# Joining a tile's sums and features on Pool in the count stage of a graph kernel

### Which function is being tuned?

```python
msg = node_feats[src] + edge_feats
agg_sum = segment_sum(msg, dst, num_segments=N)
deg = segment_sum(ones, dst, num_segments=N)
agg_mean = agg_sum / maximum(deg, 1.0)[:, None]
```

### What does the change do?

The two adds and the scaling of a tile move from VectorE to Pool, as a function `joins` that Pool calls in its loop behind `load_targets`, for the tile two back. VectorE keeps `degree_of`, the degree's maximum with 1 and its reciprocal, behind group 3. Pool scales by a broadcast column. A new semaphore, `rdeg_made`, tells Pool that the reciprocal is there.

```diff
@@ gpsimd
             pool.wait_ge(q.rel_made, i + 1)
             load_targets(pool, s, b, A, i, odd, q)
+            joins(i - 2, odd)
+
+        def joins(i, odd):
+
+            stage, h = (b.stagef0, b.stagef1)[odd], b.stageh
+            pool.wait_ge(q.sums_staged, i + 2)
+            nc.gpsimd.tensor_tensor(h[:, 0:D], h[:, 0:D], h[:, D:2 * D], ALU.add).then_inc(q.pool_own, 1)
+            pool.wait_ge(q.feats_staged, i + 2)
+            pool.wait_ge(q.pool_own, 2 * i + 1)
+            nc.gpsimd.tensor_tensor(stage[:, :], stage[:, :], h[:, 0:D], ALU.add).then_inc(q.pool_own, 1)
+            pool.wait_ge(q.rdeg_made, i + 1)
+            pool.wait_ge(q.pool_own, 2 * i + 2)
+            nc.gpsimd.tensor_tensor(stage[:, :], stage[:, :], b.rdeg[:, 1:2].broadcast_to([T, D]),
+                                    ALU.mult).then_inc(q.sums_joined, 1)
+
+        pool.sem_inc(q.sums_joined, 1)
         by_pairs(pool, load)
+        for i in (G - 2, G - 1):
+            joins(i, i % 2)
@@ vector
+        def degree_of(i):
+
+            dve.wait_ge(q.sums_staged, i + 2)
+            dve.wait_ge(q.sums_joined, i + 1)
+            nc.vector.tensor_scalar(b.rdeg[:, 0:1], b.stageh[:, 2 * D:], HSCALE, 1.0, ALU.mult,
+                                    ALU.max).then_inc(q.join_own, 1)
+            dve.wait_ge(q.join_own, i + 1)
+            nc.vector.reciprocal(b.rdeg[:, 1:2], b.rdeg[:, 0:1]).then_inc(q.rdeg_made, 1)
+
         def tile(i, odd, pair, joins=True):
             for g in range(NG):
                 group(i, odd, g)
@@
-                if joins and g == 2:
-                    join_sums(nc, s, b, dve, i - 2, q)
                 if joins and g == 3:
-                    join_features(nc, s, b, dve, i - 2, odd, q)
-                if joins and g == 4:
-                    mean_of(nc, s, b, dve, i - 2, odd, q)
+                    degree_of(i - 2)
@@
         for i in (G - 2, G - 1):
-            join_sums(nc, s, b, dve, i, q)
-            join_features(nc, s, b, dve, i, i % 2, q)
-            mean_of(nc, s, b, dve, i, i % 2, q)
+            degree_of(i)
```

More of the change, by code:

```diff
@@ L561, in counts_sems @@
              "feats_staged", "sums_staged", "sums_joined", "join_own", "agg_stored", "feats_in0", "feats_in1",
-             "dk_in0", "dk_in1", "rel_made", "hots_made", "feats_used", "dve_own", "pool_own")
+             "dk_in0", "dk_in1", "rel_made", "hots_made", "feats_used", "dve_own", "pool_own", "rdeg_made")
     return record(**{n: sem(n + tag) for n in names})
@@ L660, in tile @@
                     hots(i, g - 1)
-                if joins and g == 2:
-                    join_sums(nc, s, b, dve, i - 2, q)
                 if joins and g == 3:
-                    join_features(nc, s, b, dve, i - 2, odd, q)
-                if joins and g == 4:
-                    mean_of(nc, s, b, dve, i - 2, odd, q)
+                    degree_of(i - 2)
         dve.sem_inc(q.rel_made, 2)
-        dve.sem_inc(q.sums_joined, 1)
         tile(0, 0, 0, False)
```

### What does the profiler show before the change?

The page is one execution under the profiler, slowest core; times in us unless marked ns, Lnnn a source line. Parts: engine busy times, 40 slices in busy tenths (PEclk is TensorE's granted clock), DMA queues, the critical chain, the costliest instruction groups (busy, mean ns, idle before and its releaser), DMA issues. The chain is left out here.

```text
span 1013.5 us, 25970 instructions
## 1 busy us (share of the span) xinstructions
PE 876.5 (86%) x9002; PEld 572.2 (56%) x9002; DVE 681.9 (67%) x1560; ACT 310.6 (31%) x722; POOL 92.3 (9%) x182
## 2 busy tenths in 40 slices
PE   2248888888886974999999989999999999999994
PEld 1147777777776544455555565555555645655642
DVE  4869999999990256766766556667665566666653
ACT  0536767767662362111111131111111411111110
POOL 3511222212205001000000000000000000000000
PEclk9999999999996565999999999999999999999997
DMA  6344544545422010000000000000000000000001
GB/s 211 94 144 144 175 138 157 162 137 174 140 97 82 9 27 33 1 1 1 1 0 0 1 1 0 0 0 0 0 0 0 1 0 0 0 0 0 0 32 32
DMA packets 37821, 50.55 MB, mean 50 GB/s; under 512 B 19327, under 2 KB 24000, under 8 KB 37777
## 3 DMA queue, kind: packets, MB, share of 16 engines
q1 hardware_dynamic: 24927, 44.13, 13.4%
q10 hardware_dynamic: 8338, 4.39, 1.5%
q0 software_dynamic: 4512, 1.51, 1.3%
HBM read 42.62 MB, written 7.39 MB: 49 GB/s over the span
## 5 line engine op out<-in xcount | busy, mean ns | idle before, releaser
L1291 PE MATMUL ps<-C,vs 125*128 125x500 f16 (+1 forms) x2625 | 514.7, 352 | 3.0 <-DVE vs L1474 2.9
L1291 PEld LDWEIGHTS ps<-C,vs 125*128 125x128 f16 x2625 | 241.3, 98 | 245.9 <-DVE vs L1474 6.3
L1376 ACT ACTIVATE other<-ps 64x250 f32<-64x250 f32 (+1 forms) x195 | 71.5, 367 | 475.8 <-PE ps L1291 466.7
L628 DVE TENSOR_TENSOR hot<-digits,iotas 128x2560 f16<-128x2560 f16 x125 | 184.9, 1482 | 14.8 <-PE ps L695 9.0
L1404 DVE TENSOR_TENSOR sum<-ps,other 64x250 f32<-64x250 f32 (+1 forms) x195 | 79.0, 405 | 152.9 <-ACT other L1376 150.0
L695 PE MATMUL ps<-hot 128*128 128x125 f16 x1250 | 95.7, 222 | 32.1 <-DVE hot L628 31.0
L742 ACT ACTIVATE C<-ps 125x625 f32 (+1 forms) x125 | 89.8, 719 | 71.4 <-PE ps L695 68.1
L695 PEld LDWEIGHTS ps<-hot 128*128 128x128 f16 x1250 | 76.6, 99 | 44.2 <-ACT C L742 23.0
L505 ACT ACTIVATE C<-ps 125x500 f32 (+3 forms) x175 | 88.4, 539 | 13.3 <-PE ps L484 13.3
L478 PE MATMUL ps<-hs,C 125*128 125x129 f16 x625 | 70.4, 222 | 16.0 <-ACT stageh L512 15.7
L571 POOL DMA_DIRECT2D dk<-in_dst_dram x100 | 54.7, 549 | 172.3 <-issue 172.3
(11 more groups left out here) (177 smaller groups left out, 671.2 us busy)
## 6 DMA issues: line engine op xcount, KB each, us to landing
fx<-in_edge_attr_dram SPq DMA_DIRECT2D x50, 352.0 KB, 3.7
fx<-in_edge_attr_dram SPq DMA_DIRECT2D x25, 384.0 KB, 3.9
fx<-in_edge_attr_dram SPq DMA_DIRECT2D x25, 320.0 KB, 3.7
key_dram<-keyf SPq DMA_DIRECT2D x4, 512.0 KB, 8.1
key_dram<-keyf ACTq DMA_DIRECT2D x4, 512.0 KB, 7.4
dk<-in_dst_dram POOLq DMA_DIRECT2D x50, 5.5 KB, 3.3
xa<-in_x_dram SPq DMA_DIRECT2D x1, 781.2 KB
h_dram<-xca SPq DMA_DIRECT2D x1, 781.2 KB
```

The lines of the kernel that those rows point to most:

```text
L628: return nc.vector.tensor_tensor(nc_to, digit.unsqueeze(3).broadcast_to([P, blocks, 2, P, HALF]), both_iotas.unsqueeze(1).broadcast_to([P, ...
L1291: last = nc.tensor.matmul(ps[:, at:at + kn * T], source[:, k * 2 * D:(k + 1) * 2 * D], b.C[:, k * s.NP + k0 * T:k * s.NP + (k0 + kn) * T], ...
L1376: last = nc.scalar.activation(other[n % 2][to_row:to_row + D, 0:w], ps[row:row + D, at + k * T:at + k * T + w], ACT.Copy)
```

### What were the times without the change?

| | before |
|---|---|
| median of 3 runs | 1017.05 us (1016.85 to 1017.13) |
| profiled execution | 1015.17 us, span 1013.5 us |
| TensorE (PE) busy | 876.5 us, 86% |
| VectorE (DVE) busy | 681.9 us, 67% |
| ScalarE (ACT) busy | 310.6 us, 31% |
| Pool busy | 92.3 us, 9% |
| 80 to 280 us: DVE busy | 48.0 to 48.5 us in each 50 us |
| 80 to 280 us: PE busy | 41.8 to 42.6 us in each 50 us, granted clock 1.00 |
| 80 to 280 us: Pool busy | 10.7 to 11.7 us in each 50 us |

### What did the forecast say?

VectorE, paced by late target loads behind Pool's join, was to bound the count stage: 14.9 us a tile against 9.72, about 5.1 us more for 22 tiles, 112 us, giving 1129 us, between 1100 and 1156 us.

### Faster or slower?

Change in run time: +12.3%.

The changed kernel took 1142.61 us (median of 4 runs, 1141.48 to 1143.95) against 1017.09 us before: 1.1232 times, with a 95% interval of 1.1213 to 1.1252. The profiled execution took 1143.17 us, with a span of 1141.5 us.

What follows compares the result with a forecast made beforehand.

Steps and rivals of the forecast that it cites:

- the order of Pool's program: In the count stage, the next tile's loads would stand behind a join that waits for VectorE's reciprocal; slower 0.94.
- the loop: Count stage: reciprocal, scaling on Pool, four loads, landing, `rel`, groups 1 to 3, reciprocal; 14.9 us a tile against 9.72.
- Pool's scaling: Scaling by the reciprocal on Pool, with its signals, put at 0.3 us a tile, estimated from VectorE's 0.25 us.
- the landing: Time from the fourth load's start on Pool until the targets have landed for VectorE's `rel`, put at 3.2 us.
- Pool's 1.28 us: Time from Pool's release to the start of its first load of a tile, added after the scaling.
- the sum: Per tile, 6.5 us to the reciprocal, 0.3 scaling, 1.28 to first load, 3.64 to fourth, 3.2 landing: 14.9 us.
- the gain on VectorE: Two adds and a scaling off VectorE save about 0.3 us a tile; about 1009 us if loads stayed early; faster 0.04.
- TensorE's clock: TensorE, waiting longer in the count stage, may drop its clock; the longer tile has room, so nothing was added.

### Why the time rose, and where the prediction held

**The main cause is the order of Pool's program, as predicted.** The forecast was that the loads of the next tile's targets, now behind a join that waits for VectorE's reciprocal, would become a link of VectorE's loop. In the changed kernel VectorE waits 121.8 us for these loads, in 22 tiles; before it never waited for them. With all of Pool's arithmetic kept and only the loads put ahead of the join, the wait is gone and the kernel takes 1029.17 us instead of 1142.61. With Pool's arithmetic left out of it and only the wait put into the kernel before, it takes 1130.14 us. The order of the loads is thus worth 113 us by one experiment and 114 us by the other, of a loss of 125.5 us. Of the 13 us by which the kernel with the loads ahead is still slower than the kernel before, 3.0 lie in the 22 tiles from the third `rel` to the last (217.57 us against 214.57), 5.4 in the step to the next stage and 4.3 in the Chebyshev stage behind it.

**The size of the loop came out right, in part by luck.** The forecast added up 6.5 us from `rel` to the reciprocal, 0.3 us for Pool's scaling, 1.28 us to Pool's first load, 3.64 us from there to the fourth and 3.2 us for the landing: a period of 14.9 us against 9.72. Over the 22 tiles it was 331.01/22 = 15.05 us against 214.57/22 = 9.75, so 5.3 us a tile where 5.1 were forecast.

- Pool's scaling was put at 0.3 us, from VectorE's 0.25. It took 0.29 us where VectorE was idle, at the end of the stage, and 1.52 us in the loop, where it starts 0.11 us after one of VectorE's compares (207.84 after 207.73).
- Pool's 1.28 us from a release to the first load was then added on top. In the trace of the changed kernel the first load starts at the scaling's end (209.32 against 209.37), so that the two run at the same time. With the scaling left out the kernel still took 1140.49 us, and its 22 tiles 331.11 us. Scaling and issue together were 1.64 us from the reciprocal's end (207.68) to the first load, where the sum had 1.58. The total was right by luck: a term far too small was added to one that should not have been added.
- From the fourth load's start to `rel` it was 3.35 us, where 3.2 were forecast. The median landing was shorter than before, 2.1 us, but VectorE waits for the last of four, and in 21 of the 22 tiles that one took 2.7 to 3.8 us. In the last tile, whose loads were issued 9.7 us or more after the last load of edge features, it took 2.0 us. So SyncE's loads of edge features, which in the other tiles are under way at the same time, may be what makes the last load slow; no run separates the two.

**What the sum left out came after the loop.** The forecast was 1129 us, between 1100 and 1156, and the kernel took 1142.61. Of the shortfall about 4 us lie in the loop (116.4 against 112 us over the 22 tiles), and the rest behind it. Some 9.7 us of the 128.0 between the two profiled executions lie behind the last store of the means. The next stage starts 7.82 us after that store instead of 2.36. Pool's last work is now at the end of the stage, and 7.85 us pass from there to its first work in the next stage; before, Pool had been done 34 us earlier. With the loads put ahead of the join, handing the last two tiles' adds and scaling back to VectorE cut the gap from 7.80 us to 3.11 us, and the kernel from 1029.17 us to 1020.34. The other 4.0 us lie in the Chebyshev stage, whose code is the same, and their cause was not isolated.

**The step that failed is the gain on VectorE.** The forecast gave VectorE 0.3 us a tile for the operations taken off it, and 1009 us for the kernel if the loads came early; it put at nothing what Pool's arithmetic costs VectorE when both work at once. With the loads early the kernel took 1029.17 us, and 1020.34 us with the last two tiles' joins back on VectorE too, still 1.0034 times the time before (1.0022 to 1.0046). The period was about 9.9 us, not 9.4: beside Pool's adds and scaling the mean compare grew from 1482 to 1540 ns and the mean `oe` from 883 to 940 ns, 10 us in all. By the starts in the trace of the kernel with the loads ahead of the join, Pool's work delays VectorE by some 0.53 and 0.38 us in two successive tiles of 9.94 and 9.80 us, so that without it they would take 9.4 us, an estimate: the 0.3 us were there, and the term left out was larger. Pool paid too: its second add took 0.32 us where VectorE stood waiting and 1.46 us beside a compare. In the changed kernel itself this hardly shows, as VectorE mostly stands while Pool adds: the mean compare is 1500 ns there.

The Trainium skill says in "SBUF — State Buffer", section "Who interferes with whom", that VectorE and GpSimd (Pool) share a pair of SBUF ports and that a VectorE operation with two SBUF inputs contends with a GpSimd operation that reads SBUF, and in that page's section "Summary: rules for kernel authors" that the second of two such operations to issue blocks until the first is done. The traces agree: a scaling that starts 0.11 us into a compare of 1.5 us lasts a little beyond its end, 1.53 us instead of 0.29. The other way round, in the kernel with the loads ahead of the join an add on Pool that starts at 191.82 us, while an `oe` still runs (to 191.83 us), takes only 0.33 us, and the compare that follows this `oe` takes 1.77 us instead of 1.48, which fits the add going first.

**TensorE's clock was rightly left out of the sum.** Its granted clock fell to 0.79 in the stretch from 80 to 280 us, a mix of the two levels of 1.2 and 2.4 GHz, after it had begun to wait some 4 us a tile for VectorE. At the lower level a group's ten matmuls took 1.21 us instead of 0.74. But VectorE's compares waited only 3.2 us in all for these matmuls, against 9.0 before: the longer tile had room for the slower engine.

### What carries over to other kernels?

An engine that only issues loads looks idle, but how early it reaches them in its program decides how early they land: before giving it work that waits for a later result, ask what stands behind that wait, and put the loads first. Work moved to an idle engine is only free if both can run at once; price it from rows in which the two overlap, not from rows in which it ran alone. And look at who works last in a stage, because the next stage starts only when that engine is ready.

### What did the runs show of the hardware?

- Pool takes 7.8 to 8.1 us from its last work in the count stage to its first in the next one: 7.85 us in the changed kernel, 7.84 us with the loads put ahead of the join and 8.09 us with the scaling left out, the three kernels in which Pool works to the end. Where it is done 12 us or more before the next stage, the step from the last store of means to the next stage takes 2.0 to 3.1 us. What Pool does in those 7.8 us or more the profile doesn't show.
- The Chebyshev stage, unchanged, took 3.1 to 4.3 us longer in just the three kernels with this late step (594.1 to 594.6 us from its first matmul to its last, against 590.3 to 591.0 us in the other three). What the granted clock lacks to 1.00, times the length of the stretch and summed over stretches of 10 us of the profile, is 8.5 to 10.2 us in these three and 5.1 to 6.8 us in the others. All of it lies about 200 and 400 us into the stage, at the borders of its three layers. Why a late step should do this was not tried.
- The four issues for a tile took 0.53 to 0.57 us each on Pool in the stage, whether VectorE compared or not, and mostly started 1.20 to 1.25 us apart.
